# Bias halves, spare products, the centring of the context and the output turns take other places and engines

**Profile.** One profiled execution on the slowest core, in us unless ns is written; L12 is line 12 of the kernel. 1 busy time (PEld: TensorE's weight loads), 2 busy tenths in 40 slices (PEclk: granted clock), 3 DMA queues, 4 the chain that ended last, 5 costly groups with the idle time before them and its releaser, 6 DMA issues.

```text
span 166.9 us, 2934 instructions; the slowest of 8 cores (163.5 to 166.9 us)
## 1 busy us (share of the span) xinstructions
PE 157.3 (94%) x1066; PEld 125.3 (75%) x1066; DVE 109.7 (66%) x284; ACT 87.5 (52%) x160; POOL 32.7 (20%) x37
## 2 busy tenths in 40 slices
PE   7969999999998999989999999999999997899993
PEld 6644456668886898969967787888889974678992
DVE  3536835646868958896967789897758646455601
ACT  6314323348976984578776094758569412202520
POOL 2600214120119982800010400000000013110000
PEclk9999999999999999999999999999999999999999
DMA  5999999997797500056991019999999480000000
GB/s 60 234 294 281 230 342 290 283 333 253 209 238 259 204 0 4 0 190 236 234 326 57 0 45 316 283 296 346 328 326 379 141 237 16 4 0 0 0 0 31
DMA packets 9573, 30.48 MB, mean 183 GB/s; under 512 B 1484, under 2 KB 3543, under 8 KB 8024
## 3 DMA queue, kind: packets, MB, share of 16 engines
q1 hardware_dynamic: 9414, 30.30, 59.5%
q10 hardware_dynamic: 146, 0.01, 0.1%
HBM read 30.17 MB, written 0.13 MB: 182 GB/s over the span
## 4 chain that ended last, share of the span: by engine, by line
PE 75%; DVE 12%; DMA 6%; issue 2%; ACT 2%; SPq 1%; POOL 0%; DVEq 0%; ACTq 0%
PE ps L712 18%; PE ps L696 17%; PE ps L611 6%; PE ps L558 6%; DMA ct<-ctx_t 6%; PE ps L704 5%; PE ps L570 4%; PE ps L815 3%; PE ps L797 3%; PE ps L535 2%; PE ps L542 2%; DVE le L1225 2%; PE ps L625 1%; DVE low_ring L1289 1%; DVE hid L1269 1%
## 5 line engine op out<-in xcount | busy, mean ns | idle before, releaser
L919 ACT ACTIVATE high_ring<-up_ring 128x1024 fp32r<-128x1024 f32 (+5 forms) x36 | 30.1, 886 | 7.0 <-DMA up_ring<-w_in 7.0
L712 PE MATMUL ps<-down_ring,ht 128*128 128x256 f32 (+1 forms) x138 | 32.9, 380 | 0.0
L1289 DVE TENSOR_TENSOR low_ring<-up_ring,high_ring 128x1024 fp32r<-128x1024 f32 (+4 forms) x30 | 28.8, 994 | 0.0
L696 PE MATMUL ps<-high_ring,xt_h 128*128 128x512 f32 (+5 forms) x72 | 27.3, 385 | 0.0
L712 PEld LDWEIGHTS ps<-down_ring,ht 128*128 128x128 f32 (+1 forms) x138 | 24.7, 190 | 3.1 <-issue 0.3
L696 PE MATMUL ps<-low_ring,xt_h 128*128 128x512 f32 (+5 forms) x72 | 25.2, 355 | 0.0
L479 POOL TENSOR_TENSOR rstd<-var_eps,mhalf 128x1 f32<-128x1 f32 x8 | 4.7, 593 | 83.7 <-DVE var_eps L1150 78.3
L696 PE MATMUL ps<-high_ring,xt_l 128*128 128x512 f32 (+5 forms) x72 | 19.8, 356 | 0.0
L998 ACT ACTIVATE s_act<-ps,rstd 128x512 f32<-128x512 f32 (+5 forms) x18 | 10.8, 602 | 13.9 <-PE ps L696 13.8
L696 PEld LDWEIGHTS ps<-low_ring,xt_h 128*128 128x128 f32 x72 | 13.6, 189 | 1.7
L696 PEld LDWEIGHTS ps<-high_ring,xt_h 128*128 128x128 f32 x72 | 13.6, 189 | 1.7
(11 more groups left out here) (218 smaller groups left out, 237.1 us busy)
## 6 DMA issues: line engine op xcount, KB each, us to landing
up_ring<-w_in SPq DMA_DIRECT2D x11, 1024.0 KB, 10.3
down_ring<-w_in SPq DMA_DIRECT2D x12, 512.0 KB, 9.3
down_ring<-w_in SPq DMA_DIRECT2D x4, 384.0 KB, 8.3
up_ring<-w_in SPq DMA_DIRECT2D x2, 768.0 KB, 13.4
ct<-ctx_t SPq DMA_DIRECT2D x2, 512.0 KB, 9.4
cn<-ctx_n SPq DMA_DIRECT2D x1, 1024.0 KB, 15.5
up_ring<-w_in SPq DMA_DIRECT2D x2, 512.0 KB, 15.3
rest_w<-rest_in SPq DMA_DIRECT2D x1, 1024.0 KB, 17.3
```

The costliest lines, as they stand in the source:

```text
L696: last = pe.matmul(dst, src[:, k, :], half(g, a, a + group.width), start=p == 0, stop=p == len(parts) - 1)
L712: last = pe.matmul(ps[:, Y_BANK, 0:D], ht[0:size, g % 2, a:a + P], down_ring[0:size, slot, c * D:(c + 1) * D], start=first and c == 0, sto ...
L919: return act.activation(dst, src, ACT.Copy)
L1289: last = dve.tensor_tensor(low_halves(g, a, b), weights(g, a, b), highs(g, a, b).bitcast(F32), ALU.subtract)
```

**Timings so far.**

| | before |
|---|---|
| median of 3 runs | 168.09 us (167.17 to 191.05) |
| profiled execution, its own time | 168.88 us |
| span of its slowest core, core 1 | 166.9 us |
| spans of the 8 cores | 163.5 to 166.9 us |
| busy: TensorE, VectorE, ScalarE, GpSimd | 94%, 66%, 52%, 20% of the span |
| shares of the chain: TensorE, VectorE, DMA | 75%, 12%, 6% |

**Task.**

```python
# layer 0: attention with clipped scores
scores = coef * einsum('bsd,bnd->bsn', Q, ctx)
scores = where(scores < 54th largest, -inf, scores)
out = einsum('bsn,bnd->bsd', softmax(scores), ctx) @ W_o.T
# layer 0: experts with bias
h = gelu(einsum('nd,edh->neh', x, w1) + b1)
# layer 1: 32 heads of width 8, normed queries and keys
out = einsum('bhnm,bhmd->bhnd', softmax(scores), v)
# layer 2: masked attention; its sum goes through a layer norm next
x = x + softmax(where(mask, x_n @ ctx.T * scale, -1e30)) @ ctx
# layer 3: retention
A = maximum(abs((Q @ K.T * decay).sum(over sequences)), 1.0)
O = einsum('hst,bthe->bshe', A, V)
Y = (O - mean) / sqrt(var + eps) * gn_gamma + gn_beta
x = x + (relu(x_n @ wg_w) * Y) @ wo_w
```

**Modification.** The products of the low bias halves move behind the queries. Eight spare products (without a use for their results) are added around the first half of the key products. VectorE forms the means of the whole context in the opening, and ScalarE subtracts them row block by row block, five blocks in the opening and three in layer 0's experts. Two output turns of layer 1 go among the last mixings, and the last of the four copies before the turns moves from VectorE to ScalarE. VectorE centres the output weights and multiplies gate with gamma and beta, both in layer 3; one low half of the expert weights that VectorE formed there is formed before.

```diff
+CENTRED_FIRST = 5
+WARM_CONTEXT = [6, 2]
...
-            def centre(dst, src, n):
-                pool.tensor_scalar(dst[:, :, D], dst[:, :, D], 1.0 / D, None, ALU.mult).then_inc(pool_step, 1)
-                pool.wait_ge(pool_step, n + 1)
-                pool.tensor_tensor(dst[:, :, 0:D], src, dst[:, :, D].unsqueeze(2).broadcast_to(list(src.shape)),
-                                   ALU.subtract).then_inc(centred, 1)
-            power(3)
-            pool.wait_ge(av_ps, 1)
-            pool.wait_ge(sums_ready, 2)
-            centre(cn, cn[:, :, 0:D], 0)
-            power(4)
-            pool.wait_ge(sums_ready, 3)
-            centre(wo_c, w_out, 1)
-            power(5)
-            power(6)
-            pool.wait_ge(wr_ready, 1)
-            pool.wait_ge(gb_ready, 1)
-            pool.tensor_tensor(wbet[:, :], wr[:, :], bet, ALU.mult).then_inc(wgb_ready, 1)
-            pool.tensor_tensor(wgam[:, :], wr[:, :], gam, ALU.mult).then_inc(wgb_ready, 1)
+            for block in (3, 4, 5, 6):
+                power(block)
...
                 turn(0)
-                bias_rows()
+                bias_highs()
                 pe.wait_ge(ld_a0, 16)
...
+                bias_lows()
+                stay_busy(WARM_CONTEXT[0])
                 pe.wait_ge(ld_ct[0], 16)
                 pe.wait_ge(qd_ready[0], 1)
-                own_keys(3, ready=[(ld_ct[1], 16), (qd_ready[1], 1)]).then_inc(sc_ps, 1)
+                own_keys(3, ready=[(ld_ct[1], 16), (qd_ready[1], 1)], spins=WARM_CONTEXT[1]).then_inc(sc_ps, 1)
...
                 for u in range(len(UNITS) + 2):
                     if u < len(UNITS):
                         scores(u)
+                    if u > LAST_UNIT:
+                        output_turn(0, u - LAST_UNIT - 1)
                     if u >= 2:
                         mix(u - 2)
-                for c in range(K):
-                    for r in range(2):
-                        output_turn(c, r)
+                for r in range(2):
+                    output_turn(1, r)
...
+            def centre(rows):
+                act.wait_ge(av_ps, 1)
+                act.wait_ge(means_ready, 1)
+                for b in range(rows.start, rows.stop):
+                    act.activation(cn[:, b, 0:D], cn[:, b, 0:D], ACT.Identity, bias=minus_means[:, b:b + 1]).then_inc(centred, 1)
...
+                    if n == 0 and i == 1:
+                        centre(slice(CENTRED_FIRST, B))
...
             copy(avt[:, 0, :], ps[:, AV_BANKS[0], 0:P]).then_inc(av_ready[0], 1)
+            centre(slice(0, CENTRED_FIRST))
             x_copy(1)
...
             mixed_copy(1, 0)
+            mixed_copy(1, 1)
             table(ACT.Silu)
...
                 dve.wait_ge(ld_cn, 16)
-                row_sums(cn, cn, slice(0, B // 2))
+                after(dve.tensor_reduce(minus_means[:, :], cn[:, :, 0:D], AX.X, ALU.add))
+                step(dve.tensor_scalar(cn[:, :, D], minus_means[:, :], 1.0 / D, None, ALU.mult))
+                dve.tensor_scalar(minus_means[:, :], minus_means[:, :], -1.0 / D, None, ALU.mult).then_inc(means_ready, 1)
                 dve.wait_ge(av_ps, 1)
...
-                    row_sums(cn, cn, slice(B // 2, B))
...
-                            low_up(g0 + i + 3, parts=[0] if i + 1 == count else (0, 1))
+                            low_up(g0 + i + 3, parts=[0] if i + 1 == count and n == 1 else (0, 1))
...
-                mixed_copy(1, 1)
                 dve.wait_ge(x_added, 2)
...
-                dve.wait_ge(ld_rest, 16)
-                row_sums(wo_c, w_out, slice(0, K))
...
                 diagonal(Z_BANKS, z3_ps, 1)
-                low_up(BASE[3] + 2, parts=[1])
+                after(dve.tensor_reduce(wo_means[:, :], w_out, AX.X, ALU.add))
+                after(dve.tensor_scalar(wo_c[:, :, D], wo_means[:, :], 1.0 / D, None, ALU.mult))
+                dve.tensor_tensor(wo_c[:, :, 0:D], w_out, wo_c[:, :, D].unsqueeze(2).broadcast_to([P, K, D]), ALU.subtract).then_inc(wo_ready, 1)
                 dve.wait_ge(at_ps, 1)
...
                                   1.0, None, ALU.max).then_inc(ad_ready, 1)
+                dve.wait_ge(wr_ready, 1)
+                dve.wait_ge(gb_ready, 1)
+                dve.tensor_tensor(wbet[:, :], wr[:, :], bet, ALU.mult).then_inc(wgb_ready, 1)
+                dve.tensor_tensor(wgam[:, :], wr[:, :], gam, ALU.mult).then_inc(wgb_ready, 1)
                 dve.wait_ge(o3_ps, 1)
```

More of the change, by code:

```diff
@@ L215, in program @@
         qss, q_y, q_a, q_b, q_h = (sb(n, [P, HEADS1]) for n in ("qss", "q_y", "q_a", "q_b", "q_h"))
+        minus_means, wo_means = sb("minus_means", [P, B]), sb("wo_means", [P, K])
         rms_eps, unused = sb("rms_eps", [P, 1]), sb("unused", [P, 1])
@@ L251, in program @@
         stored = sem("stored")
-        const_ready, dve_step, pool_step = sem("const_ready"), sem("dve_step"), sem("pool_step")
+        const_ready, dve_step = sem("const_ready"), sem("dve_step")
         mv_ready, rstd_ready, xn_ready, x_added = (sem(n) for n in ("mv_ready", "rstd_ready", "xn_ready", "x_added"))
@@ L283, in program @@
         gn_ready, gnr_ready, y3_ready, y3t_ps = (sem(n) for n in ("gn_ready", "gnr_ready", "y3_ready", "y3t_ps"))
-        sums_ready, centred, offset_ready, wbt_ps, wbt_ready, shift_ps, shift_ready = (sem(n) for n in (
-            "sums_ready", "centred", "offset_ready", "wbt_ps", "wbt_ready", "shift_ps", "shift_ready"))
+        means_ready, wo_ready, centred, offset_ready, wbt_ps, wbt_ready, shift_ps, shift_ready = (sem(n) for n in (
+            "means_ready", "wo_ready", "centred", "offset_ready", "wbt_ps", "wbt_ready", "shift_ps", "shift_ready"))
         y3t_ready = [sem("y3t_ready0"), sem("y3t_ready1")]
@@ L559, in project, with own_products @@
                 return last
-            def own_products(dst, weights, moving, steps, ready=()):
+            def own_products(dst, weights, moving, steps, ready=(), spins=0):
                 for k in range(steps):
                     if k:
+                        stay_busy(spins)
                         for signal in ready:
@@ L572, in own_products, with own_keys @@
                 return last
-            def own_keys(bank, ready=()):
+            def own_keys(bank, ready=(), spins=0):
                 return own_products(lambda rows: ps[rows, bank, 0:P], lambda k, c: qd[:, k, c],
-                                    lambda k, b: ct[:, k, keys(b)], K, ready)
+                                    lambda k, b: ct[:, k, keys(b)], K, ready, spins)
             def own_context(bank, width):
@@ L627, in key_turns, with bias_highs, bias_lows @@
                 last.then_inc(kt_ps, 1)
-            def bias_rows():
+            def bias_highs():
                 pe.wait_ge(ones_ready, 1)
[L632 to L637, removed]
+                for i, (bank, c) in enumerate(B1_BANKS):
+                    pe.wait_ge(b1_hi, i + 1)
+                    pe.matmul(ps[:, bank, 0:c.stop - c.start], ones_r[:, :], b1_h[:, c], start=True, stop=False)
+            def bias_lows():
+                for i, (bank, c) in enumerate(B1_BANKS):
+                    pe.wait_ge(b1_lo, i + 1)
+                    pe.matmul(ps[:, bank, 0:c.stop - c.start], ones_r[:, :], b1_l[:, c], start=False, stop=True).then_inc(b1_ps, 1)
             def attend0():
@@ L852, in attend2 @@
                 pe.wait_ge(ed_ready, 2)
-                pe.wait_ge(centred, 1)
+                pe.wait_ge(centred, B)
                 own_context(Y_BANK, D + 1).then_inc(y_ps, 1)
@@ L893, in retain @@
                 stay_busy(WARM_GROUP_NORM)
-                pe.wait_ge(centred, 2)
+                pe.wait_ge(wo_ready, 1)
                 pe.wait_ge(wbt_ready, 1)
@@ L1168, in key_squares @@
                                   AX.X, ALU.add).then_inc(kss_ready, 1)
-            def row_sums(dst, src, rows):
-                dve.tensor_reduce(dst[:, rows, D], src[:, rows, 0:D], AX.X, ALU.add).then_inc(sums_ready, 1)
             def attend0():
```

**Effect.** The kernel now needs 1.5% more time.

| | before | after |
|---|---|---|
| median | 168.92 us | 170.54 us |
| lowest | 167.17 us | 170.10 us |
| ratio, with its 95% interval | | 1.015 [1.0096, 1.0203] |
| profiled execution, its own time | 168.88 us | 170.33 us |
| span of its slowest core | 166.9 us | 168.5 us |

The change made the kernel 1.5% slower, some 2.5 us.

A forecast was written before the change was run, and what follows sets the result against it. Waits not running through TensorE alone bound three places; products bound the expert stages between. Opening +0.6, second experts net -0.3 and retention -0.9 sum to -0.6 us, or 167.4 us; range 165.7 to 169.3 in 8 of 10 cases.

The forecast's parts named there:

- the opening at +0.6 us: Start of the kernel, up to scaling the attention result: longer context sum and eight spare products together add 0.6 us.
- the spares at 1.8 us: Opening, around the key products: eight spare products add about 1.8 us at the faster clock, partly inside the keys' wait.
- What the spares could have bought: Opening, TensorE: the spare products may raise the clock earlier, but context landing and longer sum then hold this core; unsized.
- The alternative named as the strongest: Opening: low-clock spares delay first scores some 2 us on every core; with the sum, 3 us lost, 169.9 us; no separate chance.
- its 1.2 us for the sum: Opening, VectorE: the longer context sum's share of the 3 us loss; also the extra counted on cores 3 and 5.
- The longer sum: Opening, VectorE: whole-context sum takes about 2.3 us instead of 1.22; scaling begins near 22.85 instead of 22.45.
- Second experts and second attention: Centring on ScalarE removes TensorE's 0.73 us hidden-tile wait; two ScalarE copies ahead delay last turns about 0.4; net -0.3 us.
- Retention: Masked scores and next operation, 0.75 us each, fall to 0.2 and 0.4 with GpSimd's products on VectorE behind: -0.9 us.

**Why the prediction was wrong.**

The forecast was 167.4 us (165.7 to 169.3), a gain of 0.6 us; the kernel took 170.54 us and lost 1.5%. The main cause is the eight spare products in front of and between the key products. With them taken out of the change, and all else kept, the kernel took 167.02 us (ratio to before 0.9973); with them and the moved low halves put into the kernel before, and nothing else, it took 170.77 us (1.0173).

**The step that failed: the opening at +0.6 us, with the spares at 1.8 us at the faster clock and partly inside the wait for the keys.** Both halves of that were wrong. On six of eight cores, the slow cores, the spares ran at the low clock (1.2 GHz) and held TensorE for 3.5 to 4.0 us (2.86 and 0.96 us on core 4); only on two cores was it 1.53 and 0.64 us. And there was no wait to hide them: on the slow cores the low bias halves, at the low clock too (1.43 us), had used it up, and the key products began as soon as the spares ended. With the spares taken out, the key products followed the low halves without a wait on five of the six slow cores, and with 0.28 and 0.18 us on the sixth. The price of 1.11 us for ten half-products (a spare product runs in two halves) came from a stretch at 44 us, at the high clock. The opening itself had shown the low one: sixteen key half-products took 1.08 us there, and thirty-two took the same 1.08 us later in the same trace, at 87.5 us. The prediction named this difference and still priced the spares at the faster clock. The Trainium skill (TensorE: Matmul & The Clock Gate, What's actually happening) says that the low clock is the default and that activity releases it; the traces here agree as far as they go, since all cores start at the low clock and rise later. What sets the moment of the rise no run here shows.

**What the spares could have bought was far less than their price.** They did not make the clock rise earlier on the slow cores: the recorded rise stands at 13.0 to 15.7 us after the change, and at 13.2 to 16.3 us with the spares taken out. They pushed the next work, the key and value products, behind the rise; twelve half-products took 5.7 us there, and 5.9 to 7.4 us on the slow cores without the spares. But beside these products, between the scores and the clipped weights, VectorE searches the 54 largest in rounds, which takes 5.5 us on nearly every core in all kernels (16.82 to 22.31 on the slowest core after; 13.68 to 19.16 before). Delaying the scores delays the search one for one. With the spares the products were through when the search ended; without them they ended up to 1.5 us behind it on the slow cores, but behind the longer sum little of that showed: VectorE began to scale the attention result 3.0 us behind the clipped weights with the spares, and 3.0 to 3.4 us without. Only with half the sum left out as well did it count: there the slowest core lost 1.5 us that way, from 17.78 to 19.31.

**The alternative named as the strongest, the spares at the low clock and a loss of 3 us in the opening for 169.9 us, is what happened in the main,** with a loss of 2.9 us between the slowest cores of the two profiles. It was right that the spares run at the low clock and push the scores back, on six cores rather than on every core. Its total came out partly by luck: the scores were 3.1 us later (16.82 against 13.68), not 2, and its 1.2 us for the sum did not add to that. The range ended at 169.3 us, below this alternative's own 169.9, and no chance was given to it.

**The longer sum: forecast as 0.4 us on the slowest core and 1.2 us on others, measured as 1.05 us where TensorE is in time.** It takes 2.29 us instead of 1.22, and the scaling starts 3.03 us behind the clipped weights (22.31 to 25.34 on the slowest core), where it is 1.98 us with half of the sum left out. On the slowest core before, the same stretch took 3.29 us. The forecast had the context's landing and the sum hold that core, but its scaling waited 1.14 us for TensorE's context product; so between the two slowest cores the sum adds nothing. The times do not settle its price: the changed kernel took 169.60 us with half of it left out (ratio to before 1.0123 instead of 1.015), and 166.81 instead of 167.02 us where the spares were out too, and neither step is clear of the noise. It is a second cost in the traces, and it counts by what stands beside it.

**Second experts and second attention: forecast -0.3 us in sum, measured -0.44 us.** A GpSimd subtraction of 3.85 us held up an 8-column VectorE operation (2.53 us, now 0.17), and TensorE waited for its result; that stage is 0.93 us shorter. The attention ahead of it is 0.49 us longer, forecast as 0.4 for the two copies on ScalarE; no run has these copies alone. The Trainium skill (SBUF — State Buffer, SBUF: two separate sides) calls the port pair that VectorE and GpSimd share an exclusive lock: of a GpSimd operation and a VectorE operation in a two-port mode, or with two inputs from SBUF, the later one waits for the whole of the earlier. The trace agrees: the small operation ended at 70.46, just when the subtraction ended at 70.43. It also shows that not every VectorE operation waits. Three others beside the same subtraction took as long as they do after the change; which mode an operation ran in the traces do not show:

```profile
66.89 0.22 DVE L1218 TENSOR_SCALAR lg<-ps,rstd 128x8 f32<-128x8 f32 x1
67.14 0.17 DVE L1219 MAX8 m<-lg 128x8 f32<-128x8 f32 x1
67.35 0.21 DVE L1223 TENSOR_SCALAR nlm<-m 128x1 f32<-128x1 f32 x1
```

**Retention: forecast -0.9 us, measured -1.01 us.** With GpSimd's two products moved behind them, the masked scores take 0.19 instead of 0.75 us and the next operation 0.29 instead of 0.75, and both products fit beside TensorE. As in the second experts, the two traces show this; no run moved these products alone.

What stays open: without spares and with half the sum, about 1.0 of the 1.4 us behind the opening arrive in the time. The forecast put no price on the low halves, now between queries and keys, and no run moved them alone. The traces show one: before, they ran while the query weights were still on their way (on four cores the load of these weights into TensorE sat 0.24 to 0.66 us until they came, beside the low halves), and TensorE's products waited for them on no core. Behind the queries the low halves leave that time empty: without the spares TensorE waits 0.49 to 1.03 us for the query weights on three cores, and in the run with half the sum as well 0.42 and 1.95 us on two. What decided which cores rise early (two of eight kept the high clock after, one of eight with the spares and low halves alone) was not tried either.

**What to carry to other kernels.**

A product that only keeps TensorE busy has to be priced at the clock of the place where it stands, and that is read from the length of equal products in that stretch. In front of work that everything waits for it costs most of its length, on the slowest core (here 3.5 to 4.0 us of spares cost some 3.0 us of the time); it is free only inside a wait that is still there when the engine is slow. Before buying a higher clock, look at what sets the end of the stretch: here a 5.5 us search and a 2.3 us sum on VectorE ran beside the products that were to be made faster. Before moving work, look which wait it fills, since the wait stays when the work goes. Moving GpSimd work away from beside small VectorE operations on the path paid as the rows said, about 1 us each time.

**What the runs showed of the hardware that was not expected.**

The cores of one execution rise to the high clock at very different times: after the change two had it from the queries on (1.16 us for them on core 0, 2.08 on core 4) and kept it, the others had it for good only from 13 to 16 us. Core 6 had it from the high bias halves (0.85 us, 1.43 on the other slow cores), waited 1.09 us for the query weights, ran the queries at it (1.21 us) and lost it behind them (low halves 1.43 us). It was not alone in this. In the five traces with the low halves behind the queries, 19 of 40 cores ran the high halves at the high clock (0.84 to 0.95 us). Eight of them then waited 0.42 to 1.95 us for the query weights, and all eight ran the key products at the low clock; of the eleven without such a wait, ten ran them at the high one. No run changed this wait alone. The difference, up to 6.0 us between cores of one execution, then lasts to the end, since every later stage takes the same time on all cores.

The mean granted clock of a core reads 1.000 on cores that spent their first 13 to 16 us at the low clock (on core 4 the first recorded change, to the full clock, stands at 15.7 us, and nothing is recorded ahead of it), so in an opening the lengths of known products are the safer reading.
